# A streamed 64 MB table in half-size transfers: a ring of five 512 KB buffers instead of three of 1024 KB

**Profile.** The page is one execution under the profiler, slowest core; times in us unless marked ns, Lnnn a source line. Parts: engine busy times, 40 slices in busy tenths (PEclk is TensorE's granted clock), DMA queues, the critical chain, the costliest instruction groups (busy, mean ns, idle before and its releaser), DMA issues.

```text
span 575.6 us, 12574 instructions; the slowest of 8 cores (567.1 to 575.6 us)
## 1 busy us (share of the span) xinstructions
PE 477.9 (83%) x4830; PEld 358.2 (62%) x4830; DVE 332.3 (58%) x855; ACT 295.5 (51%) x821; POOL 232.5 (40%) x310
## 2 busy tenths in 40 slices
PE   0336566564879699999899999999999999999996
PEld 0225444443468587877578876688776777566672
DVE  0423532225357525565476988889835676578674
ACT  1025443235237533476356766576735666556773
POOL 2122541224220342007442177662354555366664
PEclk9965555556979899999898999999999999999999
DMA  8999999998699989689420011100000100000101
GB/s 226 335 333 342 329 336 334 331 335 277 205 326 328 323 308 318 236 302 310 171 76 1 2 38 56 38 2 0 2 2 1 38 1 1 37 2 1 37 2 38
DMA packets 19900, 91.80 MB, mean 159 GB/s; under 512 B 3776, under 2 KB 6208, under 8 KB 11520
## 3 DMA queue, kind: packets, MB, share of 16 engines
q1 hardware_dynamic: 14640, 74.73, 39.0%
q0 software_dynamic: 4240, 13.90, 7.1%
q10 hardware_dynamic: 960, 2.36, 1.4%
HBM read 86.78 MB, written 4.19 MB: 158 GB/s over the span
## 4 chain that ended last, share of the span: by engine, by line
PE 51%; DMA 21%; DVE 11%; ACT 5%; issue 4%; POOL 4%; SPq 2%; ACTq 0%; DVEq 0%; POOLq 0%
DMA table<-in_table 20%; PE bank L529 12%; PE bank L735 10%; PE bank L238 8%; PE bank L749 6%; PE bank L642 2%; PE bank L574 2%; DVE ch_k L1160 2%; PE bank L564 2%; PE bank L687 1%; DVE acc_u L1256 1%; SPq L256 1%; PE bank L675 1%; POOL acc_u L1354 1%; DVE ch_v L1160 1%
## 5 line engine op out<-in xcount | busy, mean ns | idle before, releaser
L238 PE MATMUL bank<-table,x_scaled 128*32 128x128 f32 x2048 | 95.6, 343 | 57.8 <-DMA table<-in_table 41.6
L238 PEld LDWEIGHTS bank<-table,x_scaled 128*32 128x32 f32 x2048 | 73.4, 136 | 73.8 <-issue 72.0
L1365 POOL DMA_DIRECT2D w_raw<-in_w_all x49 | 27.4, 559 | 149.4 <-DVE w_below L1043 99.6
L1354 POOL TENSOR_TENSOR acc_g<-acc_g 128x256 f32<-128x256 f32 x44 | 37.1, 843 | 64.1 <-DVE acc_g L1256 63.9
L735 PE MATMUL bank<-yt_hi,w_ternary 128*128 128x256 f16 x264 | 60.1, 274 | 0.9 <-DVE ch_v L1160 0.8
L735 PE MATMUL bank<-yt_lo,w_ternary 128*128 128x256 f16 x264 | 60.0, 274 | 0.0
L246 ACT ACTIVATE z_stage<-bank 128x512 f32<-128x512 f32 x32 | 19.1, 596 | 74.8 <-PE bank L238 74.7
L1256 DVE SCALAR_TENSOR_TENSOR acc_g<-bank,w_scale,acc_g 128x256 f32<-128x256 f32 x88 | 38.4, 478 | 32.6 <-ACT acc_g L957 32.6
L529 PE MATMUL bank<-xt_hi,wa_hi 128*128 128x256 f16 x192 | 52.4, 273 | 0.0
L529 PE MATMUL bank<-xt_hi,wa_lo 128*128 128x256 f16 x192 | 52.3, 273 | 0.0
L529 PE MATMUL bank<-xt_lo,wa_hi 128*128 128x256 f16 x192 | 52.3, 273 | 0.0
(11 more groups left out here) (212 smaller groups left out, 1166.1 us busy)
## 6 DMA issues: line engine op xcount, KB each, us to landing
table<-in_table SPq DMA_DIRECT2D x64, 1024.0 KB, 9.3
w_raw<-in_w_all POOLq DMA_DIRECT2D x53, 256.0 KB, 7.3
x_in<-in_x SPq DMA_DIRECT2D x1, 2056.0 KB, 12.2
out<-h SPq DMA_DIRECT2D x8, 256.0 KB, 2.1
z<-z_stage SPq DMA_DIRECT2D x112, 16.0 KB
z_tok<-z ACTq DMA_DIRECT2D x3, 512.0 KB, 4.7
dft_sb<-in_dft SPq DMA_DIRECT2D x1, 512.0 KB, 22.3
w_tok<-z ACTq DMA_DIRECT2D x1, 512.0 KB, 9.3
```

Of the source, the lines that this page charges most:

```text
L238: mm = self.nc.tensor.matmul(out, flat[:, j, m * R:m * R + GROUP], table[:, i, j, :], start=(j == 0 and m > 0), stop=(j == J - 1), tile_po ...
L1354: nc.gpsimd.tensor_tensor(first, first, second, ALU.add).then_inc(sems[f"{kind}_sum"], 1)
L1365: pool.dma_start(raw_of(kind, i), w_all[A_PIECES + i if kind == "m" else i]).then_inc(raw_loaded[n % RAW_RING], 16)
```

**Old kernel.**

| what | value |
|---|---|
| time, median of 3 runs | 581.04 us (579.16 to 624.77) |
| the profiled execution, span of its slowest core | 575.6 us (cores: 567.1 to 575.6) |
| TensorE busy (matmul) | 477.9 us, 83% |
| VectorE, ScalarE, GpSimd busy | 58%, 51%, 40% |
| chain that ended last: TensorE, DMA, VectorE | 51%, 21%, 11% |
| of it the table's transfers | 20% |
| table transfers | 64 of 1024 KB, median 9.3 us from issue to landing |
| TensorE idle until a table transfer landed | 41.6 us in 18 waits |

**Reference program.**

```python
coeff = complex(x[..., 0], x[..., 1]) * sqrt_eig          # 32 x 256 degrees x 257 orders
xt = einsum('nlm,mlk->nkm', coeff, pct)                    # pct: 257 orders x 256 degrees x 256 latitudes
h = irfft(xt, n=512, norm='forward')                       # 32 x 256 latitudes x 512
h = h + gated_delta_net(layernorm(h))                      # q, k, v, gate and output projections 512 x 512
h = h + bitlinear(silu(bitlinear(n, w_gate)) * bitlinear(n, w_up), w_down)   # n = layernorm(h), width 1408
```

**Modification.** Each step of 8 orders is brought in two transfers of 512 KB, one for each slot (the even and the odd orders), and the ring has five buffers of that size. TensorE waits before each slot's 32 matmuls for its half, and frees it behind them, so `summed` counts half-steps. SyncE's loop runs over half-steps. The host lays the table out so that a half is contiguous.

```diff
-T_RING, S_RING = 3, 2
+T_RING, S_RING = 5, 2
...
-        self.table = [sb(f"table{i}", [P, 2048]) for i in range(T_RING)]
+        self.table = [sb(f"table{i}", [P, 1024]) for i in range(T_RING)]
...
-    def load(self, eng, s):
-        if s >= T_RING:
-            eng.wait_ge(self.summed, s - T_RING + 1)
-        eng.dma_start(self.table[s % T_RING][:, :], self.source[s // H_STEPS, s % H_STEPS]).then_inc(self.t_loaded[s % T_RING], 16)
+    def load(self, eng, half):
+        if half >= T_RING:
+            eng.wait_ge(self.summed, half - T_RING + 1)
+        eng.dma_start(self.table[half % T_RING][:, :], self.source[half]).then_inc(self.t_loaded[half % T_RING], 16)
 
     def sum(self, pe, s):
...
-        pe.wait_ge(self.t_loaded[s % T_RING], 16 * (s // T_RING + 1))
...
         for slot in range(SLOTS):
+            half = s * SLOTS + slot
+            table = self.table[half % T_RING][:, :].rearrange("p (g j k) -> p g j k", j=J, k=P)
+            pe.wait_ge(self.t_loaded[half % T_RING], 16 * (half // T_RING + 1))
             for j in range(J):
                 for g in range(GROUPS):
...
-                    mm = self.nc.tensor.matmul(out, flat[:, j, m * R:m * R + GROUP], table[:, i, j, :],
+                    mm = self.nc.tensor.matmul(out, flat[:, j, m * R:m * R + GROUP], table[:, g, j, :],
                                                start=(j == 0 and m > 0), stop=(j == J - 1), tile_position=(0, g * GROUP))
-        mm.then_inc(self.summed, 1)
+            mm.then_inc(self.summed, 1)
 
     def copy(self, act, pair):
-        act.wait_ge(self.summed, 2 * pair + 2)
+        act.wait_ge(self.summed, 2 * SLOTS * (pair + 1))
...
-        for s in range(L_STEPS):
-            if s == H_STEPS:
+        for half in range(L_STEPS * SLOTS):
+            if half == H_STEPS * SLOTS:
                 sp.wait_ge(z_loaded[0], 16)
-            lg.load(sp, s)
-            if s == T_RING - 1:
+            lg.load(sp, half)
+            if half == T_RING - 1:
                 for dst, src in const_srcs:
                     sp.dma_start(dst[:], src).then_inc(const_loaded, 16)
-            if s >= T_RING and (s - T_RING) % 2:
+            if half >= T_RING and (half - T_RING) % (2 * SLOTS) == 2 * SLOTS - 1:
                 if not lg.copier_stores(pair):
                     lg.store(sp, pair)
                 pair += 1
```

More of the change, by code:

```diff
@@ L210, in load_last @@
             eng.dma_start(self.last[b][:, :, :], self.source_last[b]).then_inc(self.last_loaded, 16)
-    def load(self, eng, s):
-        if s >= T_RING:
-            eng.wait_ge(self.summed, s - T_RING + 1)
-        eng.dma_start(self.table[s % T_RING][:, :], self.source[s // H_STEPS, s % H_STEPS]).then_inc(self.t_loaded[s % T_RING], 16)
+    def load(self, eng, half):
+        if half >= T_RING:
+            eng.wait_ge(self.summed, half - T_RING + 1)
+        eng.dma_start(self.table[half % T_RING][:, :], self.source[half]).then_inc(self.t_loaded[half % T_RING], 16)
     def sum(self, pe, s):
-        half, step = divmod(s, H_STEPS)
-        table = self.table[s % T_RING][:, :].rearrange("p (m j k) -> p m j k", j=J, k=P)
-        last = self.last[half]
+        block, step = divmod(s, H_STEPS)
+        last = self.last[block]
         pair = s // 2
-        pe.wait_ge(self.t_loaded[s % T_RING], 16 * (s // T_RING + 1))
         if s % 2 == 0 and pair >= 2:
@@ L1441 @@
     table_last = table[-1].transpose(2, 0, 1, 3)
-    table = table[:-1].reshape(H_STEPS, GROUPS * SLOTS, P, J, BLOCKS, P).transpose(4, 0, 2, 1, 3, 5).reshape(BLOCKS, H_STEPS, P, 2048)
+    table = table[:-1].reshape(H_STEPS, GROUPS, SLOTS, P, J, BLOCKS, P).transpose(5, 0, 2, 3, 1, 4, 6).reshape(L_STEPS * SLOTS, P, 1024)
     eig = a["L0_tok_sqrt_eig"][0].reshape(P, J, ORDERS)
```

**After the run.** Slower: a run takes 1.3% more time than it did.

The kernel after the change takes 586.23 us (median of 4 runs, 584.4 to 588.22) beside 580.63 us for the kernel before (median of 4 runs, 579.16 to 624.77). The ratio on record is 1.0133, with a 95% interval of 1.0101 to 1.0165: slower by 1.3%, or 7.7 us. (One of the runs of before, 624.77 us, fell in a slower state of the chip, and such runs are left out of every ratio.) The times listed on record for these two kernels give less by themselves: means of 586.27 and 580.14 us, 6.1 us or 1.1%, which lies inside the interval. So the loss is 6 to 8 us. The profiled execution has a span of 582.6 us on its slowest core, beside 575.6 us before.

The account below looks back on a forecast made before the run. Transfers were taken to bound the kernel up to about 240 us and TensorE alone after 290 us. The terms -1.0 - 0.5 + 1.0 gave about -0.5 us, from 581 to 580.5 us, between 575 and 587 us.

Parts of the forecast that it names:

- the lost 0.5 MB: Ring of 2.5 MB, not 3 MB: transfers stop 1.6 us earlier once or twice when TensorE is elsewhere; 1.0 us added.
- the smaller packets: Table rows go from 8 KB to 4 KB for each partition, so packets double at the same bytes; priced at zero.
- What bounds which stretch: Transfers set the pace to about 240 us; TensorE is nearly full from 200 us and the limit alone after 290 us.
- More transfers and waits: The 64 more issues and waits lie on engines that wait for DMA there; priced at zero.
- The rival named as the strongest: Each of 64 more transfers idles the queues 0.15 us in the DMA-bound stretch: 10 us, 590 us; slower by over 2%: 0.05.
- The finer grain: Half the 1.97 us sum runs before the last half arrives: 1.0 us less at first block's end, perhaps 0.5 at second's.
- the 2 MB that are surely ahead of a sum: The part of the ring surely loaded ahead of TensorE's sum, 2 MB, is the same before and after the change.

**Why the prediction was wrong.**

The prediction was 580.5 us, between 575 and 587 us, a gain of half a microsecond. The measured 586.23 us lies just inside that range and within 2%, but on the other side: the kernel is slower by 1.3% (1.0101 to 1.0165). The main cause is the ring's lost depth, 2.5 MB instead of 3 MB. With a sixth half-size buffer and nothing else changed the ratio falls from 1.0133 to 1.0042, and in the traces the second block of latitudes, from the read of the first block's result to the last table sum, falls from 133.9 to 129.7 us. The rest is the smaller row of each transfer: 1.0060 when only that is changed in the kernel before. Two steps of the prediction failed: the lost 0.5 MB, put at 1.0 us, cost about 4 us, and the smaller packets, put at zero, cost about 3 us. That the time stayed within 2% is no merit of the sum.

- **What bounds which stretch (transfers up to about 240 us, TensorE after 290 us): right at both ends, not between.** Transfers bind up to the end of the first block, with the DMA engines at a share of 1.00, and from the last table sum on nothing changes: 289.8 us to the end before, 289.9 us after. In the second block neither is full in the kernel before: the DMA engines have a mean share of 0.89, and TensorE is busy for 115.8 of 128.8 us.
- **Smaller packets, priced at zero: wrong, a mis-sized term.** With the 1024 KB transfers and three buffers kept and the rows cut to 4 KB, the kernel took 582.03 us beside 578.26 us, and in the trace 3.2 us more up to the last sum, 1.8 us in the first block and 1.4 us in the second. The rate in the bound stretch goes from 332.6 to 328.0 GB/s, by 1.4%, and to 327.5 GB/s in the change itself. The step took the price from the weight pieces' queue, whose 3.3 KB packets ran at 21.3 GB/s for one engine while the table's queue had 20.8. The same sum for the table's own queue with 4 KB rows gives 39.5% of 16 engines over 579.7 us for 74.73 MB, or 20.4 GB/s; for the change itself (38.7% over 582.6 us) it gives 20.7, so it is a coarse one. Another queue's packets, with other bytes and addresses, were no price for this queue's, and the 1.4% at stake is less than the 2.4% by which the two queues differed. The Trainium skill, DMA: Bandwidth & Descriptors, section "Why small descriptors are slow (HBM only)", states a fixed cost of about 3 cycles a packet beside one cycle for every 32 bytes. An estimate from this section of the Trainium skill for rows of 4 KB against 8 KB is 131/128 against 259/256, 1.2% more time for the same bytes; the trace agrees in size (1.4%), but doesn't show that cycle.
- **More transfers and waits, priced at zero: right, as far as the runs show.** 128 transfers with six half-size buffers (1.0042) cost no more than 64 with equally small rows (1.0060); this holds for the transfers and the finer grain together, since both come with the half-size pieces. The rival named as the strongest, queues idle for 0.15 us at each further transfer, 10 us in all, isn't seen: between 20 and 130 us the DMA engines have a share of 0.99 or 1.00 on every core of the change, as before it. The kernel did get slower, but by another way than this rival. The Trainium skill, DMA: Bandwidth & Descriptors, section "Measured (HBM→SBUF, 128 partitions, SWDGE, issued from GpSimd)", has the rule to batch a DMA to 1 MiB or more. By that rule 512 KB pieces would lose; in a queue that always has some waiting, the runs here don't show it.
- **The finer grain, 1.0 us at the end of the first block and 0.5 us at the second: right in mechanism at the first, and small; the second isn't shown.** The sum behind the last transfer of the first block shrank from 1.97 to 1.13 us in the chain of the slowest core. It was hidden by the slower rate: the first block ends 1.9 us later all the same. Against the kernel with 64 transfers and 4 KB rows, six half-size buffers are faster by 0.2%, with intervals that overlap.
- **The lost 0.5 MB, 1.0 us: the mechanism right, the size wrong.** The step said that transfers stop 0.5 MB, or 1.6 us, earlier when TensorE is elsewhere, and that this happens once or twice, with little to lose. Between five and six buffers the DMA engines' idle in the second block falls by 5.9 us (18.3 to 12.4), about four times 1.6, and the block by 4.2 us. In the prediction the 2 MB that are surely ahead of a sum, the same in both kernels, were to carry most of it. They count only while TensorE sums without a break. In much of the second block it sums more slowly than the stream can bring, with stages of the layer between: on one core of the kernel before it took nine steps in 40 us, 236 GB/s, with the DMA engines at a share of 0.85. There the ring fills and the transfers stop, and what it holds at the end of such a stretch, at most 3 or 2.5 MB, is the lead on which the next sums run. TensorE's wait for the table in the second block rose from 7.4 to 13.4 us (mean of the cores), with six half-size buffers 11.0 us. It was taken for full there, with little to lose; but it was full because the ring let it be. The waits are also only about half of the price of depth. With five buffers TensorE was busy for 2.1 us longer than with six, 119.6 beside 117.5 us for the same matmuls, at a mean granted clock of 0.96 beside 0.97. The prediction had no term for the clock. That the further waits brought the lower clock fits the rows, but no run here holds one of the two fixed. With four half-size buffers, 2 MB, the loss is 3.5%, the clock of the second block 0.94, and the first block's rate falls to 315.6 GB/s too.

The terms as measured: +3.2 us for the rows (3.7 us by the mean span), and +3.8 us for the depth (mean spans 579.1 and 575.3 us, five buffers against six). They make the 7.1 us between mean spans of 572.0 and 579.1 us less the 0.4 us by which the kernel with six half-size buffers is shorter than the one with 4 KB rows alone (575.3 and 575.7 us); that they close is arithmetic and no check. These spans are of one execution each, from separate sessions, and by the timed ratios depth has a larger part: 0.9 of 1.3%. That the cost of the step from 3 to 2.5 MB falls in the second block is well supported by the stages. Two kernels with six half-size buffers whose loads waited in one block as if there were five support it too: 1.0152 with five in the second block and 1.0039 with five in the first, with intervals that overlap a little, from times that don't (585.9 to 591.1 us and 581.9 to 582.6 us).

**What to carry to other kernels.**

A ring's depth is bytes, and what it is worth is set by how long its consumer takes them more slowly than the stream brings them. Look at the whole run of stages, and not at one pause or only at what is ahead while the consumer is at work: here the longest pause between two sums was 6.5 us, less than the 7.9 us of stream that even 2.5 MB hold, and the lost half megabyte cost about 4 us all the same. The number of pieces cost nothing here that could be told apart, but the row length did, and 512 KB over 128 partitions has rows of 4 KB at the most. Give saved bytes back as buffers: six half-size buffers fit where three whole ones were, though even they stayed behind the kernel before, at 1.0042. A consumer that looks fully busy while a stream runs beside it may be so only thanks to the buffer, and may be busy at a lower clock: before it is called indifferent, look at what the stream's idle sums to and at the granted clock.

**What the runs showed of the hardware.**

- Rows of 4 KB in place of 8 KB for each partition lower the core's rate from 332.6 to 328.0 GB/s between 20 and 130 us, with all eight cores streaming and the engines wholly busy in both. The two traces are from separate sessions; the timed ratio of 1.0060 is from one.
- TensorE's granted clock, 1.00 being full, was 0.97 over the second block with six half-size buffers, 0.96 with five and 0.94 with four (mean of the cores), and TensorE was busy for 117.5, 119.6 and 123.5 us with the same matmuls. Within one core, ten microseconds at 0.83 with TensorE busy throughout followed ten in which it was busy for 7.89.
- A transfer that covers only 64 of the 128 partitions is a different thing. With each step of the kernel before brought in two transfers of 512 KB, one for each half of the partitions, a core moved 236 GB/s instead of 333, with 8 KB rows, the same bytes and busy engines, and the kernel took 17% longer (1.1703). The Trainium skill, SBUF — State Buffer, section "Door 1: The DMA port swizzle (why `[64,N]` ≈ `[32,N]`)", says that partitions 0 to 63 reach only 8 of the 16 ports, and 64 to 127 the other 8. By that rule such a transfer alone runs at half the ports. The loss of 29% found here lies between none and half; how far two of them in flight overlap was not measured, and no row shows the ports.
